# Transposed embeddings in a recommendation kernel, laid out with the fields contiguous behind each batch element

## The chip, the core and the metric

The kernel runs on one core of a Trainium2 chip. The metric is the device time of one execution in microseconds (us), as the median of several runs. The engines work side by side and meet at semaphores: PE (TensorE: matmuls into PSUM, its weight loads shown as PEld), DVE (VectorE), ACT (ScalarE), POOL (GpSimd, which here issues the gathers of embeddings) and SP (SyncE, which issues all other transfers). SBUF is the working memory with 128 partitions; what lies in one partition is addressed by patterns of steps and counts.

## The reference, cut to what matters

For 512 batch elements, 32 tables give one embedding of 32 numbers each. Two layers multiply every field with every field (or with a former layer's output), dimension by dimension, and mix the products with W0 and W1; the sums over the dimension go with 16 dense features through three dense layers.

```
e = stack([tbl_f[ids[:, f]] for f in range(32)], axis=1)      # 512 x 32 fields x 32 dims
x = e
for W in (W0, W1):
    z = einsum('bhd,bmd->bhmd', e, x).reshape(b, -1, 32)
    x = einsum('bpd,pj->bjd', z, W);  res.append(x)
h = concatenate([sum(concatenate(res, axis=1), axis=-1), dense_ctx], axis=1)   # 512 x 272
y = relu(relu(h @ W_top1 + b_top1) @ W_top2 + b_top2) @ W_top3
```

All of it is fp32.

## The kernel before

The batch is worked in four tiles of 128 elements. A setup stage forms corrected weights VX, VO and VS from W0 and W1: PE and ACT make them, SP stores parts to DRAM scratch and loads them back in another order as corrections (corrX, corrO, corrS), DVE adds these into VX (L482) and VO (L488), POOL adds corrS into VS (L348). This stage runs beside tile 0.

For each tile POOL issues 32 gathers, one per field (L340), into a ring of two buffers `emb`; each brings 128 partitions (batch elements) x 32 dimensions. POOL works through its program in order: tile 0, tile 1, then the addition into VS, then tiles 2 and 3. A tile's gathers wait until the tile two before it has been transposed (`et_ready`). SP waits for tile 0's gathers (L304 to L305) between two groups of its stores and loads.

DVE transposes a tile (`transpose_half`, L491) in four quarters of eight fields, each as soon as its gathers have landed: 32 x 32 blocks, so that the four groups of 32 partitions hold the dimensions, and the batch elements (BB = 32 of them for each partition group) lie along the free axis. L494 transposes the eight fields of a quarter, L495 repeats its first four behind them (EXT = 12 fields), so that a rotation of the fields can be read in one pattern. The result is `ET`.

A tile then goes through four units of eight batch elements (UB). For each unit

- DVE forms products of fields out of ET into `z` (`products`, L500): for each half of the fields two L505 (rotations within a quarter, 8 x 4 x 8 = 256 elements a partition) and one L509 (quarter against quarter, 512 elements). One such group of three is called a set here: two sets a unit, eight a tile. At the start of tiles 1 to 3 DVE forms units 0 and 1, four sets back to back; units 2 and 3 follow as their buffers come free;
- ACT spreads ET (`spread`, L356): four copies of 32 partitions x 256 elements into `E` (L360), and a copy and a square of 128 x 256 into `z2` (L363, L364). In tile 0, unit 0 this goes by halves (L367);
- PE forms sums over the dimension in PSUM (L628, L639), in two groups of four batch elements (c = 0, 1), each into its own banks;
- ACT (L385, L387, L388) and DVE (L517, L518) empty those banks into `T`. PE forms group c of the next unit only when both have emptied group c of this one.

ACT's order within a tile is: spread 0, spread 1, empty 0, spread 2, empty 1, spread 3, the ReLUs of the former tile's first dense layer, empty 2, empty 3. After the four units PE contracts T with the weights (L671, L676, L688, L692), and starts the next tile's forming in its program's order behind that. The dense layers of tile t - 1 lie within tile t; those of the last tile stand at the end. Every engine's order is written out by hand in the code; there is no scheduler.

The tensor that the change touches is allocated in L71 as [P, 4, EXT, BB]: a quarter, a field, then the batch elements contiguous. Fields of one batch element thus lie BB = 32 elements (128 bytes) apart.

Of the kernel before, what the change touches and what calls it, by code (L numbers as in the profile page):

```python
# [23 lines left out]
P = 128  # L24
F = 32
D = 32
C = 128
HALF = F // 2
QTR = F // 4
ROT = QTR // 2  # L30
EXT = QTR + ROT
QPAIRS = QTR * ROT
OWN = 2 * QPAIRS
PAIRS = OWN + QTR * QTR
Q = P // D
BB = P // Q
UB = 8
# [7 lines left out]
def build(nc, ids, tables, W0, W1, W_top1, b_top1, W_top2, b_top2, W_top3, dense, identity, out, scratch, scratch_q):  # L45
    fp32, i32 = mybir.dt.float32, mybir.dt.int32
    ALU, ACT = mybir.AluOpType, mybir.ActivationFunctionType
# [7 lines left out]
    with ctx:  # L55
        def sb(name, shape, dt=fp32):
            return ctx.enter_context(nc.sbuf_tensor(name, shape, dt))
# [4 lines left out]
        def view(handle, offset, dims, part=None):  # L62

            whole = handle[tuple(slice(None) for _ in handle.shape)] if part is None else \
                handle[(slice(*part),) + tuple(slice(None) for _ in handle.shape[1:])]
            return bass.AP(whole.tensor, whole.offset + offset, [list(whole.ap[0])] + dims)
# [1 line left out]

        idx = sb("idx", [P, TILES, F], i32)
        emb = sb("emb", [P, EMB_RING, F * D])  # L70
        ET = sb("ET", [P, 4, EXT, BB])  # L71
        z = sb("z", [P, 2, UB, 2 * PAIRS])
        z2 = sb("z2", [P, 2, UB, 2 * F])
        E = sb("E", [P, 2, UB, Q * F])
# [276 lines left out]
        def _(act):  # L351
# [4 lines left out]
            def spread(u, ring):  # L356

                for q in range(Q):
                    lo, hi = q * D, (q + 1) * D
                    nc.scalar.copy(view(E, ring * UB * Q * F + q * F, [[Q * F, UB], [QTR, 4], [1, QTR]], (lo, hi)),  # L360
                                   view(ET, u * UB, [[1, UB], [EXT * BB, 4], [BB, QTR]], (lo, hi)))
                e = view(ET, u * UB, [[1, UB], [EXT * BB, 4], [BB, QTR]])
                nc.scalar.copy(view(z2, ring * UB * 2 * F + F, [[2 * F, UB], [QTR, 4], [1, QTR]]), e)  # L363
                nc.scalar.activation(view(z2, ring * UB * 2 * F, [[2 * F, UB], [QTR, 4], [1, QTR]]), e, ACT.Square)\  # L364
                  .then_inc(e_ready, 1)

            def spread_half(u, ring, s):  # L367

                for q in range(Q):
                    lo, hi = q * D, (q + 1) * D  # L370
                    nc.scalar.copy(view(E, ring * UB * Q * F + q * F + s * HALF, [[Q * F, UB], [QTR, 2], [1, QTR]], (lo, hi)),
                                   view(ET, 2 * s * EXT * BB + u * UB, [[1, UB], [EXT * BB, 2], [BB, QTR]], (lo, hi)))
                e = view(ET, 2 * s * EXT * BB + u * UB, [[1, UB], [EXT * BB, 2], [BB, QTR]])
                columns = ring * UB * 2 * F + s * HALF
                nc.scalar.copy(view(z2, columns + F, [[2 * F, UB], [QTR, 2], [1, QTR]]), e)
                last = nc.scalar.activation(view(z2, columns, [[2 * F, UB], [QTR, 2], [1, QTR]]), e, ACT.Square)
                if s == 1:
                    last.then_inc(e_ready, 1)
# [35 lines left out]
            def tile(t, first):  # L414
                if not first:
                    act.wait_ge(et_ready, 2 * (t + 1))
                for u in range(UNITS):
                    if not (first and u < 2):
                        act.wait_ge(t_formed, 2 * (t * UNITS + u) - 2)
                    if not (first and u == 0):  # L420
                        spread(u, u % 2)
                    if first and u == 1:
                        for s in range(2):
                            for r in range(2):
                                act.wait_ge(half_stored[s][r], 16 * STORES_PART)
                    if not first:
                        if u == 1:
                            mlp_input(t - 1)
                        if u == 3:
                            mlp_hidden1(t - 1)  # L430
                    if u >= 1:
                        for c in range(2):
                            empty(u - 1, c, 2 * (t * UNITS + u - 1) + c + 1)
                for c in range(2):
                    empty(UNITS - 1, c, 2 * (t * UNITS + UNITS - 1) + c + 1)
                if not first:
                    mlp_hidden2(t - 1)
                    mlp_output(t - 1)
# [38 lines left out]
        def _(dve):  # L477
# [13 lines left out]
            def transpose_half(t, s, slot, gathers):  # L491
                for g in range(2 * s, 2 * s + 2):
                    dve.wait_ge(gathered[slot][g], gathers)
                    nc.vector.transpose(view(ET, g * EXT * BB, [[1, QTR * BB]]), emb[:, slot, g * QTR * D:(g + 1) * QTR * D])  # L494
                    last = nc.vector.transpose(view(ET, (g * EXT + QTR) * BB, [[1, ROT * BB]]),  # L495
                                               emb[:, slot, g * QTR * D:(g * QTR + ROT) * D])
                last.then_inc(et_ready, 1)
                dve.wait_ge(et_ready, 2 * t + s + 1)

            def products(u, ring, s):  # L500

                o, zo = u * UB, ring * UB * 2 * PAIRS + s * PAIRS
                for v in range(2):
                    eo = (2 * s + v) * EXT * BB + o
                    nc.vector.tensor_tensor(view(z, zo + v * QPAIRS, [[2 * PAIRS, UB], [QTR, ROT], [1, QTR]]),  # L505
                                            view(ET, eo, [[1, UB], [0, ROT], [BB, QTR]]),
                                            view(ET, eo + BB, [[1, UB], [BB, ROT], [BB, QTR]]), ALU.mult)
                eo = 2 * s * EXT * BB + o
                nc.vector.tensor_tensor(view(z, zo + OWN, [[2 * PAIRS, UB], [QTR, QTR], [1, QTR]]),  # L509
                                        view(ET, eo, [[1, UB], [BB, QTR], [0, QTR]]),  # L510
                                        view(ET, eo + EXT * BB, [[1, UB], [0, QTR], [BB, QTR]]), ALU.mult)\
                  .then_inc(z_ready[s], 1)

            def empty(u, c, group):
# [55 lines left out]
            for u in range(2):  # L570
                last = nc.vector.tensor_tensor(
                    view(w0xq, u * QTR * QTR, [[2 * QTR * QTR, 2], [QTR, QTR], [1, QTR]]),
                    view(w0T, u * QTR * F + (1 - u) * QTR, [[HALF * (F + 1), 2], [F, QTR], [1, QTR]]),
                    view(w0T, (1 - u) * QTR * F + u * QTR, [[HALF * (F + 1), 2], [1, QTR], [F, QTR]]), ALU.add)
            last.then_inc(w0x_ready, 1)

            for q0, q1 in ((0, QTR), (QTR, EXT)):
                last = nc.vector.tensor_tensor(
                    view(w0sym, q0, [[QTR * EXT, 4], [EXT, QTR], [1, q1 - q0]]),
                    view(w0T, 0, [[QTR * (F + 1), 4], [F, QTR], [1, q1 - q0]]),  # L580
                    view(w0T, 0, [[QTR * (F + 1), 4], [1, QTR], [F, q1 - q0]]), ALU.add)
# [253 lines left out]
```

## Time and profile before

| | |
|---|---|
| time, median of three runs | 286.55 us (283.86 to 287.97) |
| span of the profiled execution | 285.7 us |
| PE busy | 220.9 us, 77% |
| ACT busy | 170.3 us, 60% |
| POOL busy | 166.1 us, 58% |
| DVE busy | 147.2 us, 52% |
| gathers L340 | 128, 161.5 us busy |
| products L505 and L509 | 64 and 32, 39.9 and 35.5 us busy |
| copies L360 | 60, 40.2 us busy |

Busy shares are means over a setup stage, a stage of gathers and a last tile, which have different limits; what ends the time is read from the chain that ended last and from the timeline. An instruction's time in the trace is from its own start to its own end, and neighbours on one engine overlap a little. A gather's time on POOL is that of its issue; the transfer lands later.

### The profile page before, as it was taken

The page shows a single profiled execution, that of the slowest core. Times are in us where ns is not written, and L with a number is a line of the kernel's source. Part 1 is how long each engine was busy: PE and PEld are TensorE (multiplying, and loading weights), DVE is VectorE, ACT ScalarE, POOL GpSimd, SP SyncE. Part 2 cuts the span into 40 slices and gives each one's busy share as a digit, 9 for nine tenths or more (in the row PEclk, how much of TensorE's full clock was granted, in tenths as well). Part 3 has the DMA queues.
Part 4 walks back from the last instruction along what each step waited for, and adds up shares of the span by engine and source line. Part 5 has one row for each costly group of instructions (what it writes and reads, how often), then busy time and mean ns, then how long its engine had stood idle before and what let it go on. Part 6 is the DMA issues. An engine that isn't in the chain of part 4 may idle for free.

```text
span 285.7 us, 5670 instructions
## 1 busy us (share of the span) xinstructions
PE 220.9 (77%) x2332; PEld 187.4 (66%) x2332; DVE 147.2 (52%) x217; ACT 170.3 (60%) x363; POOL 166.1 (58%) x133
## 2 busy tenths in 40 slices
PE   2999970894857372799949996894999399859996
PEld 2433410884847272798839995783999288749995
DVE  2872403579182326999914039992220789803001
ACT  2366662899943000399997129999630699977002
POOL 4777877788797306898777779887777000000000
PEclk9999995597886857599998999997799989969999
DMA  6999984655422530000000000000000000000000
GB/s 167 279 260 278 281 230 103 150 182 133 124 105 96 153 120 25 9 0 12 12 15 16 14 14 0 7 7 14 12 15 14 2 0 0 0 0 0 0 0 0
DMA packets 29857, 20.33 MB, mean 71 GB/s; under 512 B 4449, under 2 KB 28641, under 8 KB 29362
## 3 DMA queue, kind: packets, MB, share of 16 engines
q1 hardware_dynamic: 25746, 18.03, 22.2%
q0 software_dynamic: 4096, 2.11, 4.4%
q8 instruction: 9, 0.15, 0.2%
q14 instruction: 6, 0.05, 0.1%
HBM read 11.74 MB, written 8.39 MB: 70 GB/s over the span
## 4 chain that ended last, share of the span: by engine, by line
POOL 43%; SPq 16%; issue 12%; PE 12%; DMA 8%; ACT 7%; DVE 2%; POOLq 0%
POOL emb L340 42%; SPq L268 8%; DMA corrS<-cross_scratch_quarter 5%; PE pair L628 3%; PE acc L676 3%; SPq L296 2%; SPq L291 2%; ACT T L385 2%; SPq L280 2%; SPq L243 2%; DMA emb<-tbl_in,idx 2%; POOL VS L348 2%; ACT E L360 1%; PE acc L688 1%; ACT T L387 1%
## 5 line engine op out<-in xcount | busy, mean ns | idle before, releaser
L340 POOL DMA_INDIRECT emb<-tbl_in,idx x128 | 161.5, 1262 | 41.1 <-issue 38.5
L628 PE MATMUL pair<-E,z 128*128 128x128 f32 x512 | 75.8, 309 | 36.9 <-ACT T L388 19.4
L628 PEld LDWEIGHTS pair<-E,z 128*128 128x128 f32 x512 | 69.4, 218 | 41.7 <-issue 24.5
L360 ACT COPY E<-ET 32x256 f32<-32x256 f32 x60 | 40.2, 670 | 45.8 <-DVE ET L495 45.2
L385 ACT COPY T<-sg 64x128 f32<-64x128 f32 x128 | 49.1, 384 | 13.9 <-PE sg L639 8.2
L505 DVE TENSOR_TENSOR z<-ET 128x256 f32<-128x256 f32 x64 | 39.9, 670 | 0.2
L517 DVE COPY T<-pair 64x256 f32<-64x256 f32 x32 | 18.9, 591 | 39.8 <-PE sg L639 28.5
L676 PE MATMUL acc<-T,VX 128*128 128x128 f32 x256 | 33.2, 293 | 6.9 <-DVE VX L482 6.9
L676 PEld LDWEIGHTS acc<-T,VX 128*128 128x128 f32 x256 | 32.1, 208 | 7.7 <-DVE VX L482 7.1
L509 DVE TENSOR_TENSOR z<-ET 128x512 f32<-128x512 f32 x32 | 35.5, 1110 | 0.0
L494 DVE STREAM_TRANSPOSE ET<-emb 128x256 f32<-128x256 f32 x16 | 6.8, 427 | 46.1 <-DMA emb<-tbl_in,idx 46.0
L639 PE MATMUL sg<-E,z 128*32 128x64 f32 x1024 | 22.0, 245 | 3.5 <-DVE T L518 3.5
L688 PE MATMUL acc<-T,VO 128*128 128x128 f32 x128 | 17.7, 304 | 7.5 <-DVE VO L488 7.5
L639 PEld LDWEIGHTS sg<-E,z 128*32 128x32 f32 x1024 | 18.5, 127 | 6.7 <-ACT T L388 3.6
L688 PEld LDWEIGHTS acc<-T,VO 128*128 128x128 f32 x128 | 17.2, 220 | 7.7 <-DVE VO L488 7.7
L388 ACT COPY T<-pair 128x256 f32<-128x256 f32 x32 | 20.7, 648 | 0.0
L387 ACT COPY T<-pair 64x256 f32<-64x256 f32 x32 | 19.3, 604 | 0.8
L518 DVE COPY T<-pair 128x256 f32<-128x256 f32 x32 | 19.5, 608 | 0.4
L482 DVE TENSOR_TENSOR VX<-VX,corrX 128x2048 f32<-128x2048 f32 x4 | 9.1, 2286 | 14.7 <-DMA corrS<-cross_scratch 14.7
L758 PE MATMUL pair<-w,w0x 128*128 128x512 f32 x22 | 12.3, 680 | 0.6 <-DVE w0x L566 0.6
L348 POOL TENSOR_TENSOR VS<-VS,corrS 128x1024 f32<-128x1024 f32 x1 | 4.4, 4413 | 14.1 <-DMA corrS<-cross_scratch_quarter 14.1
L671 PE MATMUL acc<-T,W0g 128*128 128x128 f32 x64 | 9.6, 311 | 1.7 <-issue 1.7
(87 smaller groups left out, 196.8 us busy)
## 6 DMA issues: line engine op xcount, KB each, us to landing
cross_scratch<-T SPq DMA_DIRECT2D x8, 512.0 KB, 5.7
w<-L_rec_W_in SPq DMA_DIRECT2D x8, 256.0 KB, 5.5
emb<-tbl_in,idx POOLq DMA_INDIRECT x128, 2.7
cross_scratch<-T SPq DMA_DIRECT2D x8, 256.0 KB, 5.5
corrX<-cross_scratch SPq DMA_DIRECT2D x4, 512.0 KB
cross_scratch_quarter<-corrX SPq DMA_DIRECT2D x4, 256.0 KB, 3.5
cross_scratch_quarter<-corrX SPq DMA_DIRECT2D x8, 128.0 KB, 3.3
corrX<-cross_scratch SPq DMA_DIRECT2D x4, 256.0 KB
```

Source lines behind the costliest of these rows:

```text
L268: sp.dma_start(dst[row:row + rotations * QTR, which, :, :].rearrange("r t j -> r (t j)"), bass.AP(cells.tensor, off + step, [[step, rotati ...
L340: pool.indirect_dma_start(out=emb[:, t % EMB_RING, f * D:(f + 1) * D], out_offset=None, in_=tables[f][:, :], in_offset=bass.IndirectOffset ...
L360: nc.scalar.copy(view(E, ring * UB * Q * F + q * F, [[Q * F, UB], [QTR, 4], [1, QTR]], (lo, hi)), view(ET, u * UB, [[1, UB], [EXT * BB, 4] ...
L385: last = nc.scalar.copy(*sg_copy(g, part, c, col))
L387: nc.scalar.copy(*own_copy(0, c, col))
L388: nc.scalar.copy(*x_copy(0, c, col)).then_inc(t_act, 1)
L505: nc.vector.tensor_tensor(view(z, zo + v * QPAIRS, [[2 * PAIRS, UB], [QTR, ROT], [1, QTR]]), view(ET, eo, [[1, UB], [0, ROT], [BB, QTR]]), ...
L509: nc.vector.tensor_tensor(view(z, zo + OWN, [[2 * PAIRS, UB], [QTR, QTR], [1, QTR]]), view(ET, eo, [[1, UB], [BB, QTR], [0, QTR]]), view(E ...
L628: last = nc.tensor.matmul(pair_ps[s][c][0:PAIRS, b * Q * F:(b + 1) * Q * F], z[:, ring, bb, s * PAIRS:(s + 1) * PAIRS], E[:, ring, bb, :], ...
L639: last = nc.tensor.matmul(sg_ps[c][row:row + F, b * Q * HALF:(b + 1) * Q * HALF], z2[:, ring, bb, g * F:(g + 1) * F], view(E, (ring * UB + ...
L676: nc.tensor.matmul(out2, VX[:, s, h, :], t_part(TX + (s * HALF + h) * P), start=(s == 0 and h == 0), stop=False)
L688: nc.tensor.matmul(out2, VO[:, h, :], t_part(TOWN + h * P), start=False, stop=False)
```

## The change

ET is laid out as [P, BB, 4 * EXT]: for each batch element the 4 x 12 fields lie contiguous, the batch elements 48 elements (192 bytes) apart. The transpositions write with that step of 48; products and spread read runs of eight contiguous fields where they read with a step of 32. Operations, their number, their shapes and their order are the same on every engine, and so is what is written to z, z2 and E. The second transposition of a quarter moves from line 495 to 496, the products from 505 and 509 to 506 and 510.

```diff
-        ET = sb("ET", [P, 4, EXT, BB])
+        ET = sb("ET", [P, BB, 4 * EXT])
...
                     nc.scalar.copy(view(E, ring * UB * Q * F + q * F, [[Q * F, UB], [QTR, 4], [1, QTR]], (lo, hi)),
-                                   view(ET, u * UB, [[1, UB], [EXT * BB, 4], [BB, QTR]], (lo, hi)))
-                e = view(ET, u * UB, [[1, UB], [EXT * BB, 4], [BB, QTR]])
+                                   view(ET, u * UB * 4 * EXT, [[4 * EXT, UB], [EXT, 4], [1, QTR]], (lo, hi)))
+                e = view(ET, u * UB * 4 * EXT, [[4 * EXT, UB], [EXT, 4], [1, QTR]])
...
-                    nc.vector.transpose(view(ET, g * EXT * BB, [[1, QTR * BB]]), emb[:, slot, g * QTR * D:(g + 1) * QTR * D])
-                    last = nc.vector.transpose(view(ET, (g * EXT + QTR) * BB, [[1, ROT * BB]]),
-                                               emb[:, slot, g * QTR * D:(g * QTR + ROT) * D])
+                    nc.vector.transpose(view(ET, g * EXT, [[1, QTR], [4 * EXT, BB]]),
+                                        emb[:, slot, g * QTR * D:(g + 1) * QTR * D].rearrange("p (f d) -> p f d", d=D))
+                    last = nc.vector.transpose(view(ET, g * EXT + QTR, [[1, ROT], [4 * EXT, BB]]),
+                                               emb[:, slot, g * QTR * D:(g * QTR + ROT) * D].rearrange("p (f d) -> p f d", d=D))
...
-                o, zo = u * UB, ring * UB * 2 * PAIRS + s * PAIRS
+                o, zo = u * UB * 4 * EXT, ring * UB * 2 * PAIRS + s * PAIRS
                 for v in range(2):
-                    eo = (2 * s + v) * EXT * BB + o
+                    eo = (2 * s + v) * EXT + o
                     nc.vector.tensor_tensor(view(z, zo + v * QPAIRS, [[2 * PAIRS, UB], [QTR, ROT], [1, QTR]]),
-                                            view(ET, eo, [[1, UB], [0, ROT], [BB, QTR]]),
-                                            view(ET, eo + BB, [[1, UB], [BB, ROT], [BB, QTR]]), ALU.mult)
-                eo = 2 * s * EXT * BB + o
+                                            view(ET, eo, [[4 * EXT, UB], [0, ROT], [1, QTR]]),
+                                            view(ET, eo + 1, [[4 * EXT, UB], [1, ROT], [1, QTR]]), ALU.mult)
+                eo = 2 * s * EXT + o
                 nc.vector.tensor_tensor(view(z, zo + OWN, [[2 * PAIRS, UB], [QTR, QTR], [1, QTR]]),
-                                        view(ET, eo, [[1, UB], [BB, QTR], [0, QTR]]),
-                                        view(ET, eo + EXT * BB, [[1, UB], [0, QTR], [BB, QTR]]), ALU.mult)\
+                                        view(ET, eo, [[4 * EXT, UB], [1, QTR], [0, QTR]]),
+                                        view(ET, eo + EXT, [[4 * EXT, UB], [0, QTR], [1, QTR]]), ALU.mult)\
                   .then_inc(z_ready[s], 1)
```

The spread by halves (L367) is changed in the same way.

## Rows read from the trace of the kernel before

**Rows 1.** Page, part 4: the chain that ended last, by engine.
```profile
POOL 43%; SPq 16%; issue 12%; PE 12%; DMA 8%; ACT 7%; DVE 2%; POOLq 0%
```

**Rows 2.** Groups by line and shape: count | busy us, mean ns of one | idle before.
```profile
L360 ACT COPY E<-ET 32x256 f32<-32x256 f32 x60 | 40.2, 670 | 45.8 <-DVE ET L495 45.2
L505 DVE TENSOR_TENSOR z<-ET 128x256 f32<-128x256 f32 x64 | 39.9, 670 | 0.2
L509 DVE TENSOR_TENSOR z<-ET 128x512 f32<-128x512 f32 x32 | 35.5, 1110 | 0.0
...
L518 DVE COPY T<-pair 128x256 f32<-128x256 f32 x32 | 19.5, 608 | 0.4
...
L363 ACT COPY z<-ET 128x256 f32<-128x256 f32 x15 | 9.7, 646 | 0.2
...
L482 DVE TENSOR_TENSOR VX<-VX,corrX 128x2048 f32<-128x2048 f32 x4 | 9.1, 2286 | 14.7 <-DMA corrS<-cross_scratch 14.7
...
L494 DVE STREAM_TRANSPOSE ET<-emb 128x256 f32<-128x256 f32 x16 | 6.8, 427 | 46.1 <-DMA emb<-tbl_in,idx 46.0
...
L371 ACT COPY E<-ET 32x128 f32<-32x128 f32 x8 | 3.3, 418 | 7.9 <-DVE ET L495 7.9
...
L392 ACT COPY xd<-denseT 16x128 f32 x3 | 0.8, 282 | 0.0
```

**Rows 3.** Timeline, hung gathers of tiles 0 and 1: start us, duration us, what.
```profile
28.50 4.10 POOL L340 DMA_INDIRECT emb<-tbl_in,idx  x1 [0.30 <-issue]
...
79.20 2.29 DVE L482 TENSOR_TENSOR VX<-VX,corrX 128x2048 f32<-128x2048 f32 x1 [5.03 <-DMA corrS<-cross_scratch]
...
79.74 2.57 POOL L340 DMA_INDIRECT emb<-tbl_in,idx  x1 [0.30 <-issue]
```

**Rows 4.** Timeline, end of the setup stage and start of tile 1.
```profile
109.72 4.41 POOL L348 TENSOR_TENSOR VS<-VS,corrS 128x1024 f32<-128x1024 f32 x1 [14.08 <-DMA corrS<-cross_scratch_quarter]
...
116.31 0.45 DVE L494 STREAM_TRANSPOSE ET<-emb 128x256 f32<-128x256 f32 x1
...
122.61 1.95 PE L692 MATMUL acc<-T,VS 128*128 128x128 f32 x16
```

**Rows 5.** Windows of L340: stretch us, its length, busy (count), clock, DMA share, GB/s.
```profile
117.30:128.71 11.41, 10.39 (x3) 0.80 0.03 6
128.71:142.81 14.10, 11.66 (x8) 1.00 0.06 12
142.81:170.25 27.44, 20.78 (x22) 0.94 0.08 15
170.25:179.51 9.26, 8.91 (x1) 1.00 0.01 2
179.51:193.06 13.55, 11.72 (x6) 1.00 0.04 7
```

**Rows 6.** Timeline, tile 2's last landing and the ends of contractions 1 and 2.
```profile
168.93 0.45 DVE L494 STREAM_TRANSPOSE ET<-emb 128x256 f32<-128x256 f32 x1 [9.29 <-DMA emb<-tbl_in,idx]
...
169.78 1.95 PE L692 MATMUL acc<-T,VS 128*128 128x128 f32 x16
...
221.34 1.95 PE L692 MATMUL acc<-T,VS 128*128 128x128 f32 x16
```

**Rows 7.** Timeline, the last tile.
```profile
222.85 0.45 DVE L494 STREAM_TRANSPOSE ET<-emb 128x256 f32<-128x256 f32 x1 [9.32 <-DMA emb<-tbl_in,idx]
...
228.19 3.39 PE L628 MATMUL pair<-E,z 128*128 128x128 f32 x16 [4.90 <-DVE z L509]
...
253.38 3.78 PE L628 MATMUL pair<-E,z 128*128 128x128 f32 x16 [4.21 <-ACT T L388]
...
258.24 1.59 ACT L385 COPY T<-sg 64x128 f32<-64x128 f32 x4 [2.49 <-PE sg L639]
...
258.70 2.05 PE L628 MATMUL pair<-E,z 128*128 128x128 f32 x16
...
275.75 1.95 PE L692 MATMUL acc<-T,VS 128*128 128x128 f32 x16
```

More of the change, by code:

```diff
@@ L371, in spread_half @@
                     nc.scalar.copy(view(E, ring * UB * Q * F + q * F + s * HALF, [[Q * F, UB], [QTR, 2], [1, QTR]], (lo, hi)),
-                                   view(ET, 2 * s * EXT * BB + u * UB, [[1, UB], [EXT * BB, 2], [BB, QTR]], (lo, hi)))
-                e = view(ET, 2 * s * EXT * BB + u * UB, [[1, UB], [EXT * BB, 2], [BB, QTR]])
+                                   view(ET, 2 * s * EXT + u * UB * 4 * EXT, [[4 * EXT, UB], [EXT, 2], [1, QTR]], (lo, hi)))
+                e = view(ET, 2 * s * EXT + u * UB * 4 * EXT, [[4 * EXT, UB], [EXT, 2], [1, QTR]])
                 columns = ring * UB * 2 * F + s * HALF
```

## The prediction

> **What bounds the kernel now.** The span of the profiled execution is 285.7 us. I read the chain that ended last first [rows 1]: 43% of it is POOL, that is the 128 gathers of embeddings, and only 7% ACT and 2% DVE. The timeline says why. After tile 1's gathers POOL waits until 109.72 us for the correction's transfers and adds them into VS [rows 4]; then come the 64 gathers of tiles 2 and 3. One gather takes 0.945 us (20.78 us for 22 undisturbed ones [rows 5]) and with its 0.30 us of issue 1.25 us, so 64 take 80 us; they took from 114.3 to 222.85, when the last landed and DVE transposed it [rows 7]. About 28 us of this are gathers that hung. After that comes the last tile: transpositions, products, forming, contraction, and 8.0 us of MLP behind the contraction's end at 275.75 + 1.95 = 277.70 [rows 7].
>
> What hangs the gathers: one takes 4.10 us at 28.50, just while DVE forms two sets of products [rows 3]; one that starts 0.54 us into a correction (L482, two SBUF operands) ends 0.82 us behind it, 82.31 against 81.49 [rows 3]. The windows of rows 5 hold the products of tiles 1 and 2: the four sets at a tile's beginning, back to back, cost 10.39 - 3 x 0.945 = 7.56 and 8.91 - 0.945 = 7.97 us of hanging; each tile's two pairs of sets behind that cost 11.66 - 8 x 0.945 = 4.10 and 11.72 - 6 x 0.945 = 6.05 us in all. So DVE's product time sits on the path, although DVE is only 2% of the chain.
>
> **The change part by part.** No instruction is added, removed or moved on any engine; only patterns change. A set is two L505 and one L509; a tile has eight sets.
>
> *Products.* Today one operand or both are read with a step of 32 elements. L505 (256 elements) takes 670 ns and L509 (512) 1110 [rows 2]: 1.72 ns an element and 230 ns fixed. L482, the same operation on contiguous rows, takes 2286 ns for 2048 [rows 2]; with the same fixed part that is 1.00 ns an element. With runs of eight contiguous elements I take this rate: 487 and 744 ns, which saves 2 x 183 + 366 = 0.73 us a set. Bounds: nothing (the runs count like steps), and 1.3 us a set if all of L482's time is per element (1.12 ns: 286 and 571). I take 0.73, which keeps the fixed part that L505 and L509 show.
>
> The Trainium skill (VectorE: DVE Perf Modes, section on the TRN2 errata) gives (N + 151)/0.96 ns for an fp32 tensor_tensor; L482's 2286 agrees. By it a set would save 0.91 us, and the sum below would be 262.6.
>
> *ACT's spread.* Four E copies and two z2 instructions a unit read ET with the same step. L360 takes 670 ns for 256 elements, L371 418 for 128; L392, 128 contiguous elements out of SBUF, takes 282 [rows 2]. The step thus costs 136 ns per 128 elements, 271 per 256, and L363 (646) has the same shape. Six times 0.27 is 1.6 us a unit. Bounds: nothing, and 1.6.
>
> *Transpositions.* Now they write with a step of 48 elements. L518, which writes 256 elements with a step, takes 608 ns against L494's 427 [rows 2]: +0.18 for 256 and +0.09 for 128, 0.27 us a quarter; I take 0.3. Below: nothing. Above: no row shows a transposition with a step; the rival below prices that.
>
> *The sum, along the path.*
> 1. Tile 0: the gather of 4.10 us hangs on two sets and on the transposition ahead of them: 2 x 0.73 - 0.3 = 1.2 us earlier. SP holds its stores and loads until tile 0's gathers have landed, so the transfers for which VS waits, and all behind them, come 1.2 earlier. Bounds 0 (the transfers are bound elsewhere) and 1.5. -1.2.
> 2. Gathers of tiles 2 and 3: two bursts of four sets, 4 x 0.73 each, and four of two sets, 2 x 0.73 each (every window of short bursts has more hanging than that to lose): -5.8 - 5.8 = -11.7. Tile 3's last gather lands at 222.85 - 1.2 - 11.7 = 210.0.
> 3. From landing to the first forming matmul it is 5.34 us today (222.85 to 228.19 [rows 7]): two sets and a quarter's transposition in it give -1.46 + 0.3 = -1.2, 214.1.
> 4. Forming the last tile. ACT's order is spread 2, empty 1, spread 3, empty 2, empty 3; the spreads of units 2 and 3 stand in it: -3.2. PE then no longer stands idle 4.21 us ahead of the last unit [rows 7] but about 1. After that wait sixteen matmuls took 3.78 us, and 2.05 for the next sixteen [rows 7]; ACT waits 2.49 us for them at 258.24. That wait goes: -2.3. Bounds 0 and -2.5. Together -5.5: forming and contraction, 277.70 - 228.19 = 49.5 us, become 44.0.
> 5. Contraction and last MLP are as they were.
>
> 285.7 - 1.2 - 11.7 - 1.2 - 5.5 = 266.1. The median of the three runs shown, 286.55, lies 0.85 above this execution: 267.
>
> *Does another engine take over first?* PE starts tile 1 behind contraction 0, at 122.61 + 1.95 = 124.56 [rows 4], 1.2 earlier then: 123.4. Tile 1 ends today at 169.78 + 1.95 = 171.73 [rows 6], 47.2 us; with two spreads and part of the cold wait gone, about 42.5: 165.9. Tile 2's gathers land at 168.93 [rows 6] less 1.2, 2.9 and 2.9, 161.9, and forming can start 4.1 later, at 166.0: level. Tile 2 then takes about 43.5, to 209.5, against today's 221.34 + 1.95 [rows 6]. Tile 3 is ready at 214.1. So the gathers bind still, with 4.5 us in hand: at 261 to 262 compute would bind, whatever more the gathers gave back. The four extra transpositions in a row at 116.31 [rows 4], 1.2 us, are hidden by contraction 0.
>
> **The rivals.**
> - *A, ACT does not gain* (0.10): its runs of eight cost as much as steps. Then tile 1 ends at 123.4 + 47.2 = 170.6, tile 2 at 217.8, tile 3 at 265.0, and 8.0 behind it 273; on the runs' scale 274. Against it: the gap of L392 to L371.
> - *B, the gathers hang for another reason* (0.05), so that shorter products give POOL nothing: only steps 3 and 4 stay, 285.7 - 1.2 - 5.5 = 279.0, or 280. Against it stands that the hanging ends 0.8 us behind DVE's instruction. The Trainium skill speaks for this one: SBUF — State Buffer, section "Who interferes with whom", says that a tensor_tensor with two SBUF inputs blocks only GpSimd operations that read SBUF, and infers that the writing of DMA descriptors goes on beside it. By that rule the gathers would not hang here; the trace shows them hanging.
> - *C, the products do not gain, ACT does* (0.07): a run shifted by one element, as the rotations read, may pay for each run. Steps 1 to 3 fall away, the transpositions add 0.6, step 4 stays: 285.7 + 0.6 - 5.5 = 280.8, or 282.
> - *D, neither gains* (0.07): the step is not what makes these reads slow. 285.7 + 0.9 = 286.6, or 287.
> - *E, the transpositions become slow* (0.05), slower than before: the 32 x 32 blocks written out with a step may cost far more than a copy's step. Let q be the extra time of a quarter (384 elements) beyond 0.3. Once DVE is late, each of three tiles pays its four quarters in a row in front of its products. Tile 1's stand at 116.31 - 1.2 = 115.1 [rows 4]; four quarters without q are about 3.6 us, two sets 2.8, 0.4 to the first matmul, three times; a tile's forming lasts about 29 (the last unit begins 25.2 us behind the first today [rows 7], some 10 until it is emptied, less 5.5), twice; the last tile 44.0 and the MLP 8.0. That is 115.1 + 20.4 + 58 + 52 = 245.5, and 12q. It meets today's time at q = 3.4, some 9 ns an element more where L494 shows 1.7 in all, and is 2% slower from q = 3.8. No row comes near.
>
> **How the numbers follow.** The forecast has the other 0.66, with its own range of 261 (compute binds) to 271 (step 1 nothing, the cold wait stays). The whole range, 260 to 280, takes in A and B and leaves out C, D and E, 0.19. About 2% is what a measurement of this kernel can tell from no change: below 280.8 are the forecast, A and B, 0.81; within 2% are C and D, 0.14; slower is E, 0.05.
>
> **What will show it.** In the profile after: L506 near 490 ns and L510 near 740; L360 near 400; L494 near 610 and L496 some 90 ns longer than now. The gathers that hang at tile starts fall from 8.5 and 8.9 us to about 5.6 and 6.0, the last gather lands near 210, VS is added near 108.5, and the wait of PE ahead of the last unit falls under 2 us. The forecast is wrong if L506 stays above 600 ns, if L494 exceeds 1 us, or if the gathers' hanging does not follow the products.

## The result and the profile after

The changed kernel takes 258.1 us in the median of four runs (257.63 to 258.41); the kernel before took 286.03 beside it (283.86 to 287.97). The ratio is 0.901, with a 95% interval of 0.896 to 0.907. The profiled execution has a span of 256.1 us, 2.0 below the median. Some executions of these kernels run longer, at a lower granted clock; the times of the experiments are medians without them. The forecast was 267 with a range of 260 to 280: the direction was right, and the gain was larger than the whole range allowed, 28 us where 19.5 had been worked out.

Part 4 of the page, the chain that ended last, by engine, for the kernel after:

```profile
PE 34%; ACT 18%; SPq 17%; POOL 12%; DMA 8%; issue 8%; DVE 3%; DVEq 0%
```

POOL has fallen from 43% [rows 1] to 12%, PE has risen from 12% to 34%, and ACT from 7% to 18%. The gathers no longer end the time; TensorE's tiles and the ACT work between them do.

The groups by line and shape that answer to rows 2 (columns as there: count | busy us, mean ns of one | idle before):

```profile
L360 ACT COPY E<-ET 32x256 f32<-32x256 f32 x60 | 24.2, 403 | 31.7 <-DVE ET L496 31.1
L506 DVE TENSOR_TENSOR z<-ET 128x256 f32<-128x256 f32 x64 | 24.0, 417 | 0.2
L510 DVE TENSOR_TENSOR z<-ET 128x512 f32<-128x512 f32 x32 | 21.9, 685 | 0.0
...
L494 DVE STREAM_TRANSPOSE ET<-emb 128x256 f32<-128x256 f32 x16 | 9.7, 607 | 28.7 <-DMA emb<-tbl_in,idx 28.6
...
L496 DVE STREAM_TRANSPOSE ET<-emb 128x128 f32<-128x128 f32 x16 | 5.9, 369 | 0.0
```

A copy of the spread costs 403 ns instead of 670, a product of 256 elements 417 instead of 670, one of 512 elements 685 instead of 1110 [rows 2]. The transposition of eight fields pays 607 instead of 427.

The timeline from the corrections to tile 1's first matmul, after (start us, duration us, what, and in brackets the wait before it). It answers to rows 4, and shows gathers under the products of a tile's start:

```profile
106.56 6.64 DVE L488 TENSOR_TENSOR VO<-VO,corrO 128x2048 f32<-128x2048 f32 x2 [7.14 <-DMA corrS<-cross_scratch_quarter]
106.64 4.41 POOL L348 TENSOR_TENSOR VS<-VS,corrS 128x1024 f32<-128x1024 f32 x1 [19.13 <-DMA corrS<-cross_scratch_quarter]
111.20 2.83 POOL L340 DMA_INDIRECT emb<-tbl_in,idx  x1 [0.16 <-issue]
...
113.25 5.52 PE L689 MATMUL acc<-T,VO 128*128 128x128 f32 x32 [8.21 <-DVE VO L488]
...
116.26 0.76 DVE L506 TENSOR_TENSOR z<-ET 128x256 f32<-128x256 f32 x2
...
116.83 1.01 POOL L340 DMA_INDIRECT emb<-tbl_in,idx  x1 [0.30 <-issue]
116.94 0.69 DVE L510 TENSOR_TENSOR z<-ET 128x512 f32<-128x512 f32 x1
...
120.39 1.95 PE L629 MATMUL pair<-E,z 128*128 128x128 f32 x16
```

The gather at 116.83 ends at 117.84, 0.82 us behind the end of the two L506 (116.26 + 0.76 = 117.02). DVE works on without a pause and the gather gets through all the same. Before, one gather at each such start hung to the end of the four sets and took 8.5 and 8.9 us [rows 5]. Of the gathers of tiles 2 and 3 one of more than 1.5 us is left, that at 111.20: it lies under an L488 and ends 0.83 behind it (114.03 against 113.20).

Before, too, some gathers got through between two products, in the shorter runs above all. Kernel before, in tile 1:

```profile
131.01 0.67 DVE L505 TENSOR_TENSOR z<-ET 128x256 f32<-128x256 f32 x1
...
131.23 1.29 POOL L340 DMA_INDIRECT emb<-tbl_in,idx  x1 [0.31 <-issue]
...
131.61 1.17 DVE L509 TENSOR_TENSOR z<-ET 128x512 f32<-128x512 f32 x1
```

This gather ends 0.84 us behind the L505 (132.52 against 131.68), although L509 has begun at 131.61. A count over the whole traces shows how often that happens. Take each gather of more than 1.0 us and each end of a product that it met: the gather had begun at least 0.13 us earlier, and another product followed at once. The gather got through at that end if it ended about 0.8 us behind it. In the kernel before that is so at 10 of 44 ends, in the kernel after at 8 of 8.

The window of all gathers of tiles 2 and 3 (stretch us, its length, POOL busy (count), clock, DMA share, GB/s):

```profile
108.00:300.00 192.00, 63.70 (x64) 0.98 0.04 6
```

63.70 us for 64 gathers is 3.2 above 64 undisturbed ones (64 x 0.945 = 60.5), and 1.9 of that is the one gather at 111.20; before it was 27.5. The same window of the kernel before:

```profile
108.00:300.00 192.00, 88.02 (x64) 0.91 0.03 7
```

The last landings of tiles 2 and 3 (L494), the first matmuls of these tiles and of the last unit (L629) and the end of the last contraction (L693), after; they answer to rows 6 and 7:

```profile
154.52 0.62 DVE L494 STREAM_TRANSPOSE ET<-emb 128x256 f32<-128x256 f32 x1 [4.99 <-DMA emb<-tbl_in,idx]
...
162.90 1.95 PE L629 MATMUL pair<-E,z 128*128 128x128 f32 x16
...
195.58 0.61 DVE L494 STREAM_TRANSPOSE ET<-emb 128x256 f32<-128x256 f32 x1 [3.49 <-DMA emb<-tbl_in,idx]
...
205.53 1.95 PE L629 MATMUL pair<-E,z 128*128 128x128 f32 x16
...
226.07 2.05 PE L629 MATMUL pair<-E,z 128*128 128x128 f32 x16 [1.12 <-ACT T L388]
...
246.20 1.95 PE L693 MATMUL acc<-T,VS 128*128 128x128 f32 x16
```

Tile 3's last gather lands at 195.58, 10 us ahead of the first matmul that uses it; no matmul at a tile's start waits any more (the brackets at 162.90 and 205.53 are missing). PE goes from 120.39 through three tiles back to back, 42.5, 42.6 and 42.6 us (to 246.20 + 1.95 = 248.15), and 8.0 us of MLP follow, to the end of the span at 256.1.

### The profile page after: what moved, and what is told of

It is laid out like the page before. It is cut to its first block, busy times and chain, and to the rows that moved or that the text cites. A ratio compares the mean times of both kernels' runs of the same rounds, so it can differ in the third digit from the quotient of the medians.

```text
span 256.1 us, 5670 instructions
## 1 busy us (share of the span) xinstructions
PE 208.8 (82%) x2332; PEld 175.5 (69%) x2332; DVE 121.3 (47%) x217; ACT 145.1 (57%) x363; POOL 133.4 (52%) x133
## 4 chain that ended last, share of the span: by engine, by line
PE 34%; ACT 18%; SPq 17%; POOL 12%; DMA 8%; issue 8%; DVE 3%; DVEq 0%
POOL emb L340 12%; PE acc L677 9%; SPq L268 8%; PE pair L629 7%; ACT T L385 6%; PE acc L689 6%; DMA corrS<-cross_scratch_quarter 6%; ACT T L387 3%; ACT E L360 3%; PE acc L693 3%; SPq L296 3%; ACT T L388 3%; DVE VO L488 3%; PE acc L672 2%; SPq L291 2%
## 5 line engine op out<-in xcount | busy, mean ns | idle before, releaser
L340 POOL DMA_INDIRECT emb<-tbl_in,idx x128 | 128.8, 1006 | 41.3 <-issue 38.6
L629 PE MATMUL pair<-E,z 128*128 128x128 f32 x512 | 68.5, 290 | 13.9 <-ACT T L388 7.7
L629 PEld LDWEIGHTS pair<-E,z 128*128 128x128 f32 x512 | 62.7, 200 | 18.4 <-issue 11.3
L360 ACT COPY E<-ET 32x256 f32<-32x256 f32 x60 | 24.2, 403 | 31.7 <-DVE ET L496 31.1
L640 PE MATMUL sg<-E,z 128*32 128x64 f32 x1024 | 20.2, 230 | 6.3 <-DVE T L519 5.9
L506 DVE TENSOR_TENSOR z<-ET 128x256 f32<-128x256 f32 x64 | 24.0, 417 | 0.2
L494 DVE STREAM_TRANSPOSE ET<-emb 128x256 f32<-128x256 f32 x16 | 9.7, 607 | 28.7 <-DMA emb<-tbl_in,idx 28.6
L640 PEld LDWEIGHTS sg<-E,z 128*32 128x32 f32 x1024 | 16.8, 116 | 9.0 <-issue 7.3
L510 DVE TENSOR_TENSOR z<-ET 128x512 f32<-128x512 f32 x32 | 21.9, 685 | 0.0
L354 ACT COPY T<-pair 128x512 f32<-128x512 f32 x11 | 6.4, 585 | 7.3 <-PE pair L759 7.3
```

The source lines that it names most:

```text
L340: pool.indirect_dma_start(out=emb[:, t % EMB_RING, f * D:(f + 1) * D], out_offset=None, in_=tables[f][:, :], in_offset=bass.IndirectOffset ...
L629: last = nc.tensor.matmul(pair_ps[s][c][0:PAIRS, b * Q * F:(b + 1) * Q * F], z[:, ring, bb, s * PAIRS:(s + 1) * PAIRS], E[:, ring, bb, :], ...
L640: last = nc.tensor.matmul(sg_ps[c][row:row + F, b * Q * HALF:(b + 1) * Q * HALF], z2[:, ring, bb, g * F:(g + 1) * F], view(E, (ring * UB + ...
```

## The experiments

Two questions: which half of the change freed the gathers, and by what. All times are medians beside the kernel before of the same session (284.4 to 285.5 us).

**One half at a time.** Both layouts are written (the transpositions of a quarter stand twice, into ES as before and into ET as after). In the first kernel the products read the new one and ACT the old one, in the second the reverse (edits against the kernel before, cut).

```diff
# e1_products_only
+        ES = sb("ES", [P, 4, EXT, BB])
...
-                e = view(ET, u * UB, [[1, UB], [EXT * BB, 4], [BB, QTR]])
+                e = view(ES, u * UB, [[1, UB], [EXT * BB, 4], [BB, QTR]])
...
+                                            view(ET, eo, [[4 * EXT, UB], [0, ROT], [1, QTR]]),
+                                            view(ET, eo + 1, [[4 * EXT, UB], [1, ROT], [1, QTR]]), ALU.mult)
# e2_spread_only
-                e = view(ET, u * UB, [[1, UB], [EXT * BB, 4], [BB, QTR]])
+                e = view(ET, u * UB * 4 * EXT, [[4 * EXT, UB], [EXT, 4], [1, QTR]])
...
+                                            view(ES, eo, [[1, UB], [0, ROT], [BB, QTR]]),
+                                            view(ES, eo + BB, [[1, UB], [BB, ROT], [BB, QTR]]), ALU.mult)
```

> DVE transposes every quarter twice, into the old layout for ACT's spread and into the new one for the products, so the products alone gain; the doubled transpositions cost about 0.6 us a quarter. Theory 1 (short contiguous products let the gathers through, and the gathers were the bound): no gather above 1.5 us outside the corrections, VS added near 107 us as in the changed kernel, a tile then lasts 47 us as ACT's spread is still slow: 122 + 3 x 47 + 8 = 271 us. Theory 2 (the gathers went through because ACT no longer reads ET with a step at the same time): gathers of 5 us and more under the four sets of products remain, 275 to 280 us.

Measured: 273.4 us (two executions, 273.35 and 273.43), span 271.6. The same window of the gathers as above, and PE's first matmuls of tiles 1 to 3 with the last contraction:

```profile
108.00:300.00 192.00, 63.60 (x64) 0.93 0.04 6
```

```profile
121.42 2.02 PE L633 MATMUL pair<-E,z 128*128 128x128 f32 x16 [0.83 <-DVE z L514]
...
169.09 1.95 PE L633 MATMUL pair<-E,z 128*128 128x128 f32 x16
...
215.93 1.95 PE L633 MATMUL pair<-E,z 128*128 128x128 f32 x16
...
261.66 1.95 PE L697 MATMUL acc<-T,VS 128*128 128x128 f32 x16
```

The gathers are as free as in the full change, by the products alone, as theory 1 expected. With ACT's old reads a tile lasts 47.7, 46.8 and 47.7 us, the 47.2 of the kernel before; so 121.4 + 142.2 + 8.0 = 271.6. This kernel is bound by its tiles, not by the gathers.

> The counterpart: ACT's spread reads the new layout, the products the old one. Theory 1: gathers of 8 to 9 us at the tiles' starts as before, last landing near 223 us, the last tile 5 us shorter: 281 us. Theory 2: no gather above 2 us, and 268 to 272 us.

Measured: 274.2 us (two executions, 272.43 and 275.91), ratio 0.961 (0.948 to 0.975). Its profiled execution has a span of 278.6 us, over both of these times, so only what hangs and what waits is read from it: the hung gather of tile 1's start, and the first matmul of tile 3.

```profile
120.02 8.42 POOL L341 DMA_INDIRECT emb<-tbl_in,idx  x1 [0.30 <-issue]
...
226.03 3.65 PE L633 MATMUL pair<-E,z 128*128 128x128 f32 x16 [7.46 <-DVE z L514]
```

The gathers hang as before (87.60 us in the window), and PE, whose tiles are short now, waits 7.46 us for tile 3. That is theory 1; its time, 281 us, was 7 too long, and no run shows why. Products alone give some 12 us, the spread alone some 11 (7 to 15 by its interval), and both together 28: each half takes away one of two chains of nearly the same length, and half of the change leaves the other chain standing.

**Is it the length of a product?** The kernel before, with each product cut into two halves of the batch, still read with a step.

```diff
+                    for h in range(2):
+                        eo = (2 * s + v) * EXT * BB + o + h * H
...
+                                                view(ET, eo, [[1, H], [0, ROT], [BB, QTR]]),
+                                                view(ET, eo + BB, [[1, H], [BB, ROT], [BB, QTR]]), ALU.mult)
```

> The kernel before with every product cut into two of half the batch elements: the reads keep their step of 32, an instruction lasts about 0.45 (128 elements) or 0.67 us (256) and no set gets shorter. Theory 1a (the length of the instruction: a gather is let through at the end of the one that it met): gathers of at most 1.6 us, and 270 to 274 us, bound by ACT's 47 us a tile. Theory 1b (back-to-back reads with a step leave no gap between instructions in which a gather gets through): gathers of 8 us and more at the tiles' starts as before, 286 to 290 us.

Measured: 290.3 us, ratio 1.019 (1.010 to 1.027). Tile 1's start, the hung gather and the last products under it:

```profile
115.30 9.30 POOL L340 DMA_INDIRECT emb<-tbl_in,idx  x1 [0.30 <-issue]
...
122.60 1.17 DVE L512 TENSOR_TENSOR z<-ET 128x256 f32<-128x256 f32 x2
```

Products of 409 and 619 ns in the mean, shorter than those of the kernel after, hang a gather for 9.30 us, to 0.83 behind the last of them (124.60 against 123.77), and for 9.55 us at tile 2's start. The length of the single product is not it.

**Is it the missing gap?** The kernel before with a memset of 16 elements behind each product, and in a second kernel with a wait of DVE for each product's end.

```diff
# e4_gaps
+                    nc.vector.memset(spare[:, (u * 2 + s) * 3 + v, :], 0.0)
# e6_waits
-                                            view(ET, eo + BB, [[1, UB], [BB, ROT], [BB, QTR]]), ALU.mult)
+                                            view(ET, eo + BB, [[1, UB], [BB, ROT], [BB, QTR]]), ALU.mult).then_inc(one_product, 1)
+                    done[0] += 1
+                    dve.wait_ge(one_product, t * 16 + done[0])
```

> The kernel before with a memset of 16 elements behind each product, which uses no second SBUF operand. Theory 1b: each memset is a gap, a gather waits for the end of one product at most: gathers of at most 2.1 us, 271 to 276 us. Theory 1a, or any in which the step itself holds the gather: it stays at 8 us and more, and the memsets make the bursts longer: 288 to 294 us.

Measured: 280.2 us, ratio 0.981 (0.970 to 0.992), 82.18 us in the window. Tile 1's start:

```profile
120.45 6.56 POOL L341 DMA_INDIRECT emb<-tbl_in,idx  x1 [0.31 <-issue]
120.48 1.18 DVE L511 TENSOR_TENSOR z<-ET 128x512 f32<-128x512 f32 x1
120.55 0.07 DVE L509 MEMSET spare<- 128x16 f32 x1
```

The memset is shown within the next product (120.55 against its start at 120.48), so it opens no gap. Some gathers get through (none over 1.98 us behind the pairs of sets), the four sets at a tile's start still hang one for 6.56 us, and 7.65 at tile 2's. That is neither of the two expectations, and taken alone it decides nothing.

> The kernel before, but DVE waits for the end of each product before it starts the next, so that no two products overlap and every end is a true gap. Theory 1b (a gather is kept out because the next product holds the second SBUF operand before the last one has let go): a gather waits for the end of one product at most, so none takes over 2.1 us outside the corrections; products cost some 0.1 us each more, 272 to 278 us, bound by ACT's 47 us a tile. Theory 3 (what the step does lasts through gaps): gathers of 6 us and more at the tiles' starts remain, 285 to 292 us.

Measured: 275.4 us, ratio 0.966 (0.958 to 0.975), span 273.3. Tile 1's start:

```profile
116.20 1.44 DVE L506 TENSOR_TENSOR z<-ET 128x256 f32<-128x256 f32 x2
...
117.41 1.06 POOL L341 DMA_INDIRECT emb<-tbl_in,idx  x1 [0.30 <-issue]
117.68 1.11 DVE L512 TENSOR_TENSOR z<-ET 128x512 f32<-128x512 f32 x1
```

The products are read with a step as before and are no shorter (684 and 1109 ns in the mean), and yet no gather outside the corrections takes over 1.65 us; the window has 68.05. The gather shown ends 0.83 us behind a product's end (118.47 against 116.20 + 1.44 = 117.64), and the next product starts only behind that end, at 117.68. So the hanging is not tied to how long DVE reads, but to whether a gather gets in between two products. A wait that costs DVE some tenths of a microsecond gave the kernel before 9 us; now its tiles bind, as in the kernel with the products alone (122.07 at tile 1's first matmul, 47.8 a tile).

**Which operand's step?** ACT reads the new layout; of each product one operand reads the new layout and the other the old one.

```diff
# e8_second_steps
+                                            view(ET, en, [[4 * EXT, UB], [0, ROT], [1, QTR]]),
+                                            view(ES, eb + BB, [[1, UB], [BB, ROT], [BB, QTR]]), ALU.mult)
# e9_first_steps
+                                            view(ES, eb, [[1, UB], [0, ROT], [BB, QTR]]),
+                                            view(ET, en + 1, [[4 * EXT, UB], [1, ROT], [1, QTR]]), ALU.mult)
```

> Both layouts are written; ACT and the first operand of every product read runs of eight, the second operand alone reads with the step of 32. Theory 4 (the second operand's reads are what keeps a gather out, and slow ones leave no gap): gathers of 8 us at the tiles' starts as with the old layout alone, products as slow as before (0.65 and 1.1 us), 272 to 280 us. Theory 5 (either operand's step does it, since the product's pace does): the same here, the difference is in the next run.

> The counterpart: the first operand reads with the step of 32, the second and ACT read runs of eight. Theory 4: products may be as slow as before, but no gather above 2.1 us outside the corrections, 258 to 264 us. Theory 5: gathers of 8 us at the tiles' starts, 272 to 280 us.

Measured with the second operand stepping: 272.0 us, ratio 0.957 (0.951 to 0.963); with the first stepping: 260.2, ratio 0.914 (0.909 to 0.920). The products of the one and of the other kernel, in this order, and the windows of their gathers in the same order:

```profile
L510 DVE TENSOR_TENSOR z<-ET,ES 128x256 f32<-128x256 f32 x64 | 35.8, 601 | 0.2
L514 DVE TENSOR_TENSOR z<-ET,ES 128x512 f32<-128x512 f32 x32 | 33.8, 1056 | 0.0
```

```profile
L510 DVE TENSOR_TENSOR z<-ES,ET 128x256 f32<-128x256 f32 x64 | 35.3, 594 | 0.2
L514 DVE TENSOR_TENSOR z<-ES,ET 128x512 f32<-128x512 f32 x32 | 21.9, 684 | 0.0
```

```profile
108.00:300.00 192.00, 78.00 (x64) 0.96 0.04 6
```

```profile
108.00:300.00 192.00, 67.62 (x64) 0.97 0.04 6
```

With the second operand stepping gathers behind the corrections take up to 5.81 us (at 164.75; both theories expected 8), with the first stepping at most 1.80, as theory 4 expected. The 256 products are as slow in the one kernel as in the other (601 and 594). A gather under them in the first kernel, and one in the second:

```profile
131.81 1.10 DVE L510 TENSOR_TENSOR z<-ET,ES 128x256 f32<-128x256 f32 x2
132.00 2.72 POOL L341 DMA_INDIRECT emb<-tbl_in,idx  x1 [0.31 <-issue]
132.84 1.05 DVE L514 TENSOR_TENSOR z<-ET,ES 128x512 f32<-128x512 f32 x1
```

```profile
130.09 0.62 DVE L510 TENSOR_TENSOR z<-ES,ET 128x256 f32<-128x256 f32 x1
...
130.22 1.26 POOL L341 DMA_INDIRECT emb<-tbl_in,idx  x1 [0.30 <-issue]
```

The first misses the ends of two 256 products and gets through behind the 512 product (134.72 against 133.89). The second ends 0.77 us behind the first 256 product (131.48 against 130.71), although the next has begun at 130.62. Counted as above, at ends between two 256 products gathers got through at 6 of 12 in the first kernel and at 13 of 13 in the second. At these ends the pace of the product and the product behind it are the same in both kernels, and what differs is which operand steps. That speaks for theory 4 and against the pace, but it is a count in one execution of each kernel, and the kernels differ in one thing more: the 512 product repeats each element of its first operand eight times, so its first operand hardly steps, and it stays fast (684) in the second kernel and slow (1056) in the first.

**Long contiguous products.** The kernel after, with the products of units 0 and 1 written as one instruction of twice the elements at a tile's start.

```diff
-                    for u in range(2):
-                        dve.wait_ge(t_formed, 2 * (t * UNITS + u) - 2)
-                        for s in range(2):
-                            products(u, u, s)
+                    dve.wait_ge(t_formed, 2 * t * UNITS)
+                    for s in range(2):
+                        products_both(s)
```

> The kernel after, with the products of the first two units of a tile written as one instruction of twice the elements (contiguous, 512 and 1024 elements). If a gather waits for the end of a product and the strided products' hanging over several products came from their missing gaps: a gather under such a doubled product waits to its end only, so gathers at a tile's start grow to about 1.3 to 1.9 us and none reaches 3 us; about 256 to 259 us. If it is the length of an unbroken run of DVE work that decides: hung gathers of 3 us and more come back at the starts of the tiles, and the time is 260 to 266 us.

Measured: 259.5 us (259.31 to 259.57), 64.94 us in the window. Tile 1's start:

```profile
117.75 1.21 DVE L524 TENSOR_TENSOR z<-ET 128x1024 f32<-128x1024 f32 x1
...
118.35 1.43 POOL L340 DMA_INDIRECT emb<-tbl_in,idx  x1 [0.30 <-issue]
...
118.89 1.28 DVE L520 TENSOR_TENSOR z<-ET 128x512 f32<-128x512 f32 x2
...
121.65 2.02 PE L642 MATMUL pair<-E,z 128*128 128x128 f32 x16 [1.06 <-issue]
```

A contiguous product of 1.21 us, longer than the strided ones in the mean (670 and 1110 ns), holds a gather to its own end and no further (119.78 against 118.96, 0.82 behind), though the next product has already begun at 118.89. No gather under products takes over 1.46. The 1.6 us over the kernel after are another matter: unit 0's products are ready later, and tile 1 starts at 121.65 instead of 120.39.

**What bounds the kernel after.** If it is PE from tile 1's start on, earlier gathers bring nothing and an earlier start brings all. In this kernel DVE adds corrS into VS behind VO, and POOL goes on with tile 2's gathers without waiting for the corrections. The second label is the same kernel once more, the third the kernel after beside it.

```diff
-                if t == 1:
-                    pool.wait_ge(squares_act, QTR // WPB)
...
-                    nc.gpsimd.tensor_tensor(VS[:, :, :], VS[:, :, :], corrS[:, :, :], ALU.add).then_inc(v_squares, 1)
...
+                    nc.vector.tensor_tensor(VS[:, :, :], VS[:, :, :], corrS[:, :, :], ALU.add).then_inc(v_squares, 1)
```

> The changed kernel, with the addition into VS on DVE behind the two into VO instead of on POOL, whose gathers of tiles 2 and 3 then follow tile 1's at once. In the changed kernel the additions into VO take 3.3 us each beside POOL's addition, those into VX 2.3 alone. Theory: the gathers bind no longer, the setup stage and PE do; VO is ready 2 us earlier and PE's tiles begin 2 us earlier: 256 us. Rival: the gathers of tile 2 now run beside SP's loads of corrections and delay them, 258 to 261 us.

> The kernel after, with the addition of the scores' correction moved from GpSimd to VectorE behind the other addition, once more in more rounds beside the kernel after. If the corrections' chain sets the start of tile 1's products: 255 to 257 us, under the kernel after by 1 us or more. If the landing of the corrections' rows sets it: the same as the kernel after within 0.5 us.

> The kernel after, unchanged, timed on the same chip as the two others: 257.6 to 258.5 us by the runs so far.

Measured: 257.4 us (256.07 to 257.73) the first time; then 257.1 (256.31 to 257.87) against 257.8 (256.84 to 259.49) of the kernel after in the same session. The two can't be told apart. In the profile of the second time the setup's last matmuls and the start of tile 1 stand so:

```profile
112.20 6.51 PE L686 MATMUL acc<-T,VO 128*128 128x128 f32 x32 [6.46 <-DVE VO L483]
...
120.33 1.95 PE L626 MATMUL pair<-E,z 128*128 128x128 f32 x16
```

The last gather is issued at 172.1, 21 us earlier than in the kernel after (193.16), and the span is 256.1 in both: the gathers no longer bind. Both additions into VO take 4.62 us together now, since POOL's long addition no longer runs beside them (6.64 at 106.56 above). That starts the contraction 1.05 us earlier, at 112.20 instead of 113.25, but it takes 6.51 us instead of 5.52, and tile 1 starts at 120.33 as against 120.39. This differs from one execution to the next. In the first profile of the same kernel the contraction takes 5.83 us from 111.92, tile 1 starts at 119.38, and the span is 255.2. In the second profile of the kernel after (the third label) it takes 6.21 us from 112.53, and tile 1 starts at 120.36. So an earlier start of the contraction reaches tile 1 only in part, or not at all; the expected 1 us is not shown in the time.

## Why the prediction was wrong, step by step

**The step that failed is step 2.** It let the gathers' hanging shrink by as much as the products did, four sets of 0.73 us at a tile's start and two in each short burst, 11.7 us in all. Its premise, that the hanging is as long as DVE's run of products, came from rows of strided products, under which a gather missed most ends that it met [rows 3, 5]. With contiguous reads a gather waits for the end of one product, whatever follows it, and the hanging all but vanished: 88.02 - 63.70 = 24.3 us. The forecast of 5.6 and 6.0 us for the hung gathers at the tile starts met 1.01 and 1.08 us. The prediction's own sign of being wrong came true: the hanging does not follow the products. The experiments show the condition from both sides: shorter strided products hang gathers as long as before, long contiguous ones don't, and strided ones with a wait between them don't either. The range had no case for this; "all hanging goes" was not among the rivals, and it should have been, since rows 5 held 25.7 us to lose and the sum used 11.7. That the change took away nearly all of it was luck, as far as the prediction goes: nothing in its working led there.

**Step 1 was too small for the same reason.** Its bounds were 0 and 1.5 us, by the products' time again. The gather that took 4.10 us in tile 0 [rows 3] has no counterpart after (the two under these products, at 29.67 and 30.95, take 0.97), which is 3.15 us, and the addition into VS starts at 106.64 instead of 109.72 [rows 4], 3.1 us earlier. The two sizes fit the link that step 1 claimed, from tile 0's gathers through SP to the corrections, but they don't show that it passes the gain on in full: in the kernel after's second profile the addition starts at 105.92, and in the kernel with the spread alone, whose products are those of the kernel before, no gather of tile 0 took over 1.82 us. With both steps tile 3's last gather lands 27.3 us earlier, 222.85 [rows 7] to 195.58, where 210.0 was forecast.

**The floor was seen and mis-sized.** The text said that at 261 to 262 compute would bind whatever the gathers gave back, and compute does bind. Its terms were 123.4 for tile 1's start, 42.5, 43.5 and 44.0 us for the tiles, and 8.0 behind them: 261.4. Measured are 120.39, 42.5, 42.6, 42.6 and 8.0: 256.1. Of the 5.3 us, 3.0 are the start: 1.9 from step 1, and most of the rest from VO's contraction, 5.52 us where it was 6.44, as this row of the kernel before's timeline shows:

```profile
116.34 6.44 PE L688 MATMUL acc<-T,VO 128*128 128x128 f32 x32 [7.54 <-DVE VO L488]
```

These are the shares in the one execution shown; in the kernel after's second profile the contraction starts 3.8 us earlier than before and takes 6.21, with the same start of tile 1 (120.36). The other 2.3 are the last two tiles. In tile 3's 44.0 the slow first matmuls behind its wait had been left in, 3.39 us for sixteen [rows 7] where they take 1.95 now; tile 2 was taken 0.9 too long. Had step 2 been right in full, the forecast would have stopped at 262 and still been some 4 us too long.

**The products were a little better than taken.** A set saves (2 x (670 - 417) + (1110 - 685)) ns = 0.93 us, not 0.73. The time per element came out as taken, (685 - 417)/256 = 1.05 ns instead of 1.72; the fixed part, which I had kept at 230 ns, fell to some 150. The Trainium skill (VectorE: DVE Perf Modes, the section on the TRN2 errata) gives 424 and 691 ns for these sizes, and the trace agrees within 7 ns. Another page of the Trainium skill (Vector Engine (DVE) Microarchitecture Reference, section "Measured stream behaviour on trn2") has 1.05 ns a column for contiguous runs and 1.73 to 1.76 when one source or both hop by 4 KiB at every element, on 32-bit integers. The trace agrees here too, 1.05 after and 1.72 before; I had not drawn on it. On this path the difference is worth nothing: the products are hidden once PE binds.

**Right were** ACT's gain (L360 at 403 ns, forecast near 400), the price of the transpositions (607 ns, forecast near 610, and 103 ns more for the shorter one where 90 was taken), tile 1's 42.5 us, and step 4: PE's wait ahead of the last unit is 1.12 us at 226.07, forecast about 1, where it was 4.21 [rows 7]. In the kernel with the spread unchanged a tile lasts 47.4 us in the mean, which rival A had at 47.2.

**The rivals.** A, C, D and E fall: ACT gains, the products gain, and the transpositions cost what the nearest row said. B, that the gathers hang for another reason than the products' length, was right in its doubt and wrong in its sign: the reason is another, and this change removes it. The Trainium skill (SBUF — State Buffer, section "Who interferes with whom") says that an instruction of VectorE with two SBUF inputs contends with GpSimd instructions that read SBUF, and infers that the writing of descriptors goes on beside a tensor_tensor. The trace shows gathers hanging on such products in both kernels, after to the end of one of them, before mostly to a later end. B took this to leave gathers alone. But a gather here takes its indices from `idx`, which lies in SBUF, so the first half of the rule may be the one that bears on it; no run here separates the reading of the indices from the writing of the descriptors.

**What stays open.** Why a gather misses most ends of strided products and none of contiguous ones. In the trace neighbouring products overlap by about 0.07 us in both kernels, so the rows of DVE show no gap in the one that is missing in the other; only the wait opened one, of 0.04 us (117.64 to 117.68). The two kernels with one operand each point to the reads of the second operand; by what means these keep a gather out, no run shows.

## What to carry to other kernels

Where one engine's work hangs another's instruction, ask first when the hung one gets through (at the end of an instruction, or behind a run of them), and price the case that all of the hanging goes beside the one that it shrinks in proportion. Then work out the next bound with the same corrections in it, its start above all, because that is where the time will end. And where two chains are of nearly the same length, each half of a change shows less than its share: here 12 and 11 us one by one, and 28 together.

## What the runs showed of the hardware that was not expected

- A gather under back-to-back VectorE products with two SBUF operands ended 0.81 to 0.84 us behind the end of one of them, and 0.77 to 0.78 behind the slow 256 products whose first operand alone steps. Which end it was differed: the next with contiguous reads (under products of up to 1.21 us) or with a wait between the products, mostly a later one with a step of 32 elements (34 of 44 ends missed in the kernel before; 9.30 us to the end of a run of 24 short products).
- A ScalarE copy of 32 x 256 elements took 403 ns with runs of eight and 670 with a step of 32 elements, 1.04 ns an element for the step; a VectorE transposition of 128 x 256 that writes with a step of 48 elements took 607 ns against 427.
- Two additions of 128 x 2048 on VectorE took 6.64 us beside a GpSimd addition of 128 x 1024, and 4.62 without it.
- The contraction of VO, the same 32 matmuls, took 5.52 us from 113.25 behind 8.21 us without a matmul in the profiled execution of the kernel after shown above, and 6.51 from 112.20 behind 6.46 us with VS on VectorE (second profile). The granted clock from 112.2 to 119.0 us was 0.66 in the one and 0.59 in the other, between the two levels 0.5 (1.2 GHz) and 1.0 (2.4 GHz), and 1.00 in the next 6 us in both. In that execution the lower clock took back what the earlier start had won.
